# Last turn with dense products ahead of the keeping and layers handed over in quarters; first turn with two tables loaded later and the next selections ahead of the weights

## The chip, the cores and the metric

One core of one Trainium2 chip runs the whole program. The metric is device microseconds of one execution; the median of the kernel before is 378.13 us.

## What is computed

A recommendation tower on 2048 rows. Each row looks up one 128-wide vector in each of 26 tables; with its dense vector that makes 27 vectors. All 351 inner products of pairs go, with the dense vector taken twice, through three layers.

```
e = stack([tbl_0[ids[:, 0]], ..., tbl_25[ids[:, 25]]], axis=1)        # 2048 x 26 x 128
all_vecs = concatenate([dense[:, None, :], e], axis=1)                # 27 vectors a row
flat = einsum('bnd,bmd->bnm', all_vecs, all_vecs)[:, rows, cols]      # 351 pairs
h = concatenate([dense, flat, dense], axis=1)                         # 607
h = maximum(h @ W_top1 + b_top1, 0)                                   # 512
h = maximum(h @ W_top2 + b_top2, 0)                                   # 256
y = h @ W_top3                                                        # 2048 x 1
```

## The kernel before

**Tiling.** A turn is 256 rows, two tiles of 128; there are 8 turns (0 to 7). The order on each engine is the order in which the code is written, and semaphores join the engines. Sixteen tables (eighteen in turns 0, 3, 5 and 7) are fetched by GpSimd, one indirect DMA of 128 rows each, and turned on PE by `transpose_group` (`T` below), four tables to a bank. The other ten (five groups of two) are looked up on PE: VectorE writes a one-hot selection (`make_selection`, four pieces to a group, a ring of four), and `look_up` multiplies it with the table held in SBUF as a high and a low fp32r part. Three PSUM banks, `vec_ps`, go round. ScalarE (ACT) copies each result into `vecs` (`keep_looked_up`, `keep_group`, `keep_dense`).

**A tile.** `gram(turn, u, part)` makes the inner products of tile `u`, a quarter of the 128 rows in each of four parts; each product is 27x27 and four of them stand side by side in partitions 0, 32, 64 and 96. VectorE's `pick_products` transposes `gram_ps` in two steps into `gram_b` and copies the 351 wanted values; `tile_pairs` turns them on PE, `keep_pairs` (ACT) writes the high and `lower_pairs` (VectorE) the low part. Layer 1 has four outputs `o` of 128, layer 2 two; each product of two fp32 numbers is three fp32r matmuls. `relu1` (ACT) and `lower_h1` (VectorE) hand layer 1 over in two banks, `relu2` gives layer 2, `layer3` and `give_y` the result. The layers of a turn run in the look-ups of the next one.

**First turn.** SP queues tables 0 to 7, ids and weights, then tables 8 and 9 (640 KB each, used only in turn 1). PE runs `gram(0, 0, ...)` among the transposes of tile 1, `look_up(1, 0)`, `gram(0, 1, ...)`, `tile_pairs(0, 0)`. Ahead of `look_ups(1)` PE waits until `weights_lo` is 3, which is after the third subtraction of `split_weights` on VectorE. On ACT `keep_pairs(0, 0)` stands behind `keep_dense(1)`, which waits for the second `gram_made`.

**Last turn.** No later turn's look-ups stand beside its layers, so these run alone. `keep_running` is idle matmuls while PE would wait.

Of the kernel before, what the change touches and what calls it, by code (L numbers as in the profile page):

```python
# [36 lines left out]
def dlrm_tower(nc, dense_by_dim, ids_gather, ids_matrix, gather_tables, matrix_tables,  # L37
# [35 lines left out]
    QUARTER = Q // 4  # L73
    H1 = w1_dense.shape[1]
# [32 lines left out]
    with ctx:  # L107
# [49 lines left out]
        y_row = h2_t[0:1, 0, :]  # L157
        ident = sb("ident", [P, P])
# [12 lines left out]
        def h1_bank(turn, bank):  # L171
            return row_ps[:, :].rearrange("p (o b) -> p o b", b=UB) if turn == TURNS - 1 and bank == 1 else h1_ps[:, :, :]
# [43 lines left out]
        pairs_picked = sem("pairs_picked")  # L216
        pairs_made = sem("pairs_made")
# [6 lines left out]
        h2_kept = sem("h2_kept")  # L224
        y_made = sem("y_made")
# [20 lines left out]
        def dve_keeps(turn, k):  # L246

            return turn == TURNS - 1 and k >= len(groups_in(turn)) and k % 2 == 1
# [41 lines left out]
        y_rows = y.rearrange("(t b) o -> t o b", b=UB)  # L290
        TILE = [slice(u * P, (u + 1) * P) for u in range(U)]
# [6 lines left out]
        def _(sp):  # L298
# [40 lines left out]
            sp.dma_start(cols[:, :], columns[:, :]).then_inc(weights_in, 16)  # L339
            for m in range(8, NMT):  # L340
                table_to_low(m)
            for turn in range(1, TURNS):
                for g in looked_up_in(turn):
                    if turn > 1 or g > 0:
                        ids_to_ring(turn, g)
# [26 lines left out]
        def _(pe):  # L372
# [55 lines left out]
            def tile_pairs(turn, u):  # L428
                tile = turn * U + u
                pe.wait_ge(pairs_picked, tile + 1)  # L430
                wait_bank(pe, "X", turn, u)
# [5 lines left out]
            def products(out, w_hi, w_lo, x_hi, x_lo, start, stop):  # L437

                nc.tensor.matmul(out, w_hi, x_lo, start=start, stop=False, skip_group_check=True)  # L439
                nc.tensor.matmul(out, w_lo, x_hi, start=False, stop=False, skip_group_check=True)  # L440
                return nc.tensor.matmul(out, w_hi, x_hi, start=False, stop=stop, skip_group_check=True)  # L441

            def layer1_dense(turn, bank):
# [8 lines left out]
                for o in (2 * bank, 2 * bank + 1):  # L452
                    rows_o = slice(o * P, (o + 1) * P)
                    products(h1_bank(turn, bank)[:, o % 2, :], w1s_hi[:, rows_o], w1s_lo[:, rows_o], dense_hi[:, :], dense_lo[:, :],
                             o % 2 == 0, False)
# [9 lines left out]
            def layer1_pairs_of(turn, o):  # L465
                if o == 0:
                    pe.wait_ge(pairs_high, (turn + 1) * U)
                    pe.wait_ge(pairs_low, (turn + 1) * U)
                rows_o = slice(o * P, (o + 1) * P)
# [473 lines left out]
```

## Time and profile before

| | us |
|---|---|
| runs | 381.71, 378.13, 377.44 |
| median | 378.13 |
| the profiled execution | 378.57 |
| its span | 376.8 |
| PE busy in the span | 338.4 (90%) |
| VectorE, ACT, GpSimd busy | 257.2, 120.3, 261.8 |

The span is read by stretches of one engine's instructions in order of time. PE is the busy engine; where it is idle, the row behind the idle time names what ended it. "issue" means that the profile shows nothing that PE waited for. The records of fp32 matmuls come in pairs, so the 32 products of a `gram` part are 64 records.

### The profile page before, as it was taken

What the parts mean: (1) busy time and instruction counts of PE and PEld (TensorE: products, weight loads), DVE (VectorE), ACT (ScalarE), POOL (GpSimd) and SP (SyncE); (2) the same over time, 40 slices, a digit from 0 to 9 for tenths busy, and PEclk for the clock granted to TensorE, in tenths of its full rate; (3) what the DMA queues carried; (4) which work ended last, traced back from release to release, by engine and by line L of the source; (5) the groups of instructions that cost most, each with busy time, mean ns of one, the idle gap of its engine ahead of it and who ended that gap; (6) DMA issues with size and microseconds to landing.
All of it is one profiled execution on the core that took longest, in us unless ns stands there. A gap on an engine that the chain in (4) does not pass through costs nothing.

```text
span 376.8 us, 13800 instructions
## 1 busy us (share of the span) xinstructions
PE 338.4 (90%) x6302; PEld 311.7 (83%) x6302; DVE 257.2 (68%) x258; ACT 120.3 (32%) x201; POOL 261.8 (69%) x280
## 2 busy tenths in 40 slices
PE   0665767999999998999999999999999998999896
PEld 0665657998889987899989989898989997898795
DVE  3998839997759937594659937792869925851431
ACT  3676336222223240234223240423132330422212
POOL 6777778777777777777777777777777777776000
PEclk9999969999999999999999999999999999999999
DMA  6999953431423325232533325232433223121000
GB/s 186 247 243 243 216 143 107 107 83 51 127 80 85 79 57 136 71 79 54 123 86 80 83 58 131 75 78 57 122 85 93 68 76 104 52 56 52 4 3 0
DMA packets 18080, 36.55 MB, mean 97 GB/s; under 512 B 5638, under 2 KB 7310, under 8 KB 18022
## 3 DMA queue, kind: packets, MB, share of 16 engines
q0 software_dynamic: 8704, 17.84, 19.1%
q1 hardware_dynamic: 9302, 17.82, 18.6%
q8 instruction: 50, 0.82, 0.9%
q14 instruction: 8, 0.07, 0.1%
q10 hardware_dynamic: 16, 0.01, 0.0%
HBM read 35.64 MB, written 0.01 MB: 95 GB/s over the span
## 4 chain that ended last, share of the span: by engine, by line
PE 83%; DMA 6%; ACT 4%; issue 4%; DVE 2%; SPq 1%; ACTq 0%; DVEq 0%
PE vec_ps L391 20%; PE vec_ps L393 18%; PE gram_ps L423 13%; PE h_ps L439 8%; PE vec_ps L408 7%; PE h_ps L440 6%; PE h_ps L441 6%; DMA table_raw<-tbl 6%; PE h_ps L502 2%; ACT vecs L636 2%; PE vec_ps L433 1%; PE h_ps L497 1%; ACT vecs L652 1%; ACT table_hi L603 1%; DVE select L788 1%
## 5 line engine op out<-in xcount | busy, mean ns | idle before, releaser
L366 POOL DMA_INDIRECT rows<-tbl,index x272 | 260.9, 959 | 84.0 <-issue 81.4
L788 DVE TENSOR_TENSOR select<-ids,row_ps 125x1024 fp32r<-125x1024 int32 (+1 forms) x144 | 178.6, 1299 | 3.7 <-DMA ids<-ids_matrix 3.7
L391 PE MATMUL vec_ps<-select,table_hi 125*128 125x256 f32 x624 | 158.1, 293 | 21.4 <-DVE table_lo L771 15.9
L393 PE MATMUL vec_ps<-select,table_lo 125*128 125x256 f32 x624 | 153.8, 284 | 1.2 <-issue 1.2
L391 PEld LDWEIGHTS vec_ps<-select,table_hi 125*128 125x128 f32 x624 | 119.5, 192 | 27.5 <-issue 20.8
L393 PEld LDWEIGHTS vec_ps<-select,table_lo 125*128 125x128 f32 x624 | 120.3, 193 | 1.4 <-issue 1.4
L423 PE MATMUL gram_ps<-vecs 128*27 128x27 f32 x4096 | 54.3, 194 | 10.8 <-issue 7.6
L423 PEld LDWEIGHTS gram_ps<-vecs 128*27 128x27 f32 x4096 | 44.7, 105 | 23.0 <-issue 12.4
L636 ACT COPY vecs<-vec_ps 128x512 f32<-128x512 f32 x36 | 29.2, 811 | 96.0 <-PE vec_ps L393 96.0
L839 DVE STREAM_TRANSPOSE gram_b<-gram_ps 128x864 f32<-128x864 f32 x16 | 17.3, 1081 | 45.8 <-PE gram_ps L423 45.8
L652 ACT COPY vecs<-vec_ps 128x512 f32<-128x512 f32 (+1 forms) x69 | 41.7, 657 | 12.3 <-PE vec_ps L408 12.3
L807 DVE SCALAR_TENSOR_TENSOR h_lo<-h_ps,h_hi 128x512 fp32r<-128x512 f32 x15 | 10.4, 691 | 50.9 <-ACT h_hi L661 50.9
L408 PE MATMUL vec_ps<-ident,rows 128*128 128x128 f32 x272 | 39.4, 281 | 1.1 <-ACT vecs L652 0.6
L408 PEld LDWEIGHTS vec_ps<-ident,rows 128*128 128x128 f32 x272 | 31.2, 143 | 3.1 <-issue 2.8
L668 ACT ACTIVATE h_t<-h_ps,cols 128x256 f32<-128x256 f32 x16 | 6.7, 471 | 70.2 <-PE h_ps L441 70.2
L439 PE MATMUL h_ps<-pairs_lo,w1p_hi 118*128 118x256 f32 x90 | 26.2, 291 | 0.1
L441 PE MATMUL h_ps<-pairs_hi,w1p_hi 118*128 118x256 f32 x90 | 25.4, 282 | 0.0
L440 PE MATMUL h_ps<-pairs_hi,w1p_lo 118*128 118x256 f32 x90 | 25.3, 281 | 0.0
L661 ACT ACTIVATE h_hi<-h_ps 128x512 fp32r<-128x512 f32 x15 | 9.0, 598 | 45.5 <-PE h_ps L441 45.5
L439 PE MATMUL h_ps<-h_lo,w_hi 128*128 128x256 f32 x64 | 20.1, 314 | 0.1
L441 PE MATMUL h_ps<-h_hi,w_hi 128*128 128x256 f32 x64 | 18.5, 288 | 0.0
L440 PE MATMUL h_ps<-h_hi,w_lo 128*128 128x256 f32 x64 | 18.4, 287 | 0.0
(67 smaller groups left out, 280.3 us busy)
## 6 DMA issues: line engine op xcount, KB each, us to landing
ids<-ids_matrix SPq DMA_DIRECT2D x36, 240.0 KB
rows<-tbl,index POOLq DMA_INDIRECT x272, 2.6
table_raw<-tbl SPq DMA_DIRECT2D x6, 480.0 KB
table_raw<-tbl SPq DMA_DIRECT2D x4, 600.0 KB
dense_t<-dense_by_dim SPq DMA_DIRECT2D x8, 128.0 KB
w1p<-w_pairs SPq DMA_DIRECT2D x1, 672.0 KB
ids<-ids_matrix SPq DMA_DIRECT2D x36, 10.0 KB
w2s<-w SPq DMA_DIRECT2D x1, 512.0 KB
```

Of the source, the lines that this page charges most:

```text
L366: nc.gpsimd.indirect_dma_start(out=rows[r][:, v * D:(v + 1) * D], out_offset=None, in_=gather_tables[v][:, :], in_offset=bass.IndirectOffs ...
L391: nc.tensor.matmul(half, table_hi[m][:, c, :], chosen, start=c == 0 and i == 0, stop=False, skip_group_check=True)
L393: last = nc.tensor.matmul(half, table_lo[m][:, c, :], chosen, start=False, stop=c == STEPS[group] - 1, skip_group_check=True)
L408: last = nc.tensor.transpose(bank_of("T", turn, k)[:, i * P:(i + 1) * P], rows[r][:, v * D:(v + 1) * D], ident[:, :])
L423: last = nc.tensor.matmul(gram_ps[q * Q:q * Q + NV, j * PITCH:j * PITCH + NV], mine, mine, start=True, stop=True)
L439: nc.tensor.matmul(out, w_hi, x_lo, start=start, stop=False, skip_group_check=True)
L440: nc.tensor.matmul(out, w_lo, x_hi, start=False, stop=False, skip_group_check=True)
L441: return nc.tensor.matmul(out, w_hi, x_hi, start=False, stop=stop, skip_group_check=True)
L636: nc.scalar.copy(vecs[:, :, :, at:at + 2].rearrange("p u b m -> p (u b) m"), bank_of("M", turn, group)[:, :].rearrange("p (m b) -> p b m", ...
L652: nc.scalar.copy(vecs[:, u, :, place_of(group)], bank_of("T", turn, k)[:, 0:len(group) * P].rearrange("p (v b) -> p b v", b=P)).then_inc(k ...
L788: nc.vector.tensor_tensor(select[:, k % SELECT_RING, 0:half, :], ids[slot][:, i:i + 1, :].broadcast_to([KV, half, UB]), numbers, ALU.is_eq ...
L839: nc.vector.transpose(gram_b[:, 0:NV * PITCH], src[:, 0:NV, :])
```

## The change

In words, engine by engine:

- SP: ids of group 1 of turn 1 come ahead of tables 8 and 9, and these two wait for the first `gram_made`.
- First turn, PE: the parts of `gram(0, 0, ...)` are spread among the transposes of tile 1, and those of `gram(0, 1, ...)` among the halves of `look_up(1, 0)`.
- First turn, VectorE: the constants for `pairs_lo` and `pairs_hi` shrink to two memsets (ACT copies them out); selection (1, 1), `lower_pairs(0, 0)` and `pick_products(0, 1)` now stand ahead of `split_weights`. ACT: `raise_table(8)` and `(9)` stand behind `keep_pairs(0, 0)`.
- All turns: the products with the high part of the input come first (`with_high`), those with the low part behind them (`with_low`), and the wait for the low part moves with them.
- Last turn: `pick_products(7, 0)` ahead of the keeping, which goes to ACT but for one group; `layer1_dense(7, 0)` ahead of `gram(7, 1, 0)`, `layer3(6)` two gram parts later; the last pick is shared by VectorE and ACT (`pick_first`); `keep_running(10)` becomes the dense product of output 3; layer 1's outputs 2 and 3 are handed over singly; layer 2's two outputs are in two banks and kept by ACT and VectorE at once; layer 3 runs in four quarters of 64 columns and `y` is written from four partitions.

```
 # SP
+            ids_to_ring(1, 1)
+            sp.wait_ge(gram_made, 1)
             for m in range(8, NMT):
                 table_to_low(m)
...
 # PE, first turn
             gram(0, 0, 0)
+            transpose_group(0, n)
             gram(0, 0, 1)
-            transpose_group(0, n)
             transpose_group(0, n + 1)
             gram(0, 0, 2)
+            transpose_group(0, n + 2)
+            transpose_group(0, n + 3)
             gram(0, 0, 3)
-            for k in range(n + 2, 2 * n):
-                transpose_group(0, k)
-            look_up(1, 0)
-            for part in range(4):
-                gram(0, 1, part)
+            transpose_group(0, n + 4)
+            look_up_one(1, 0, 0)
+            gram(0, 1, 0)
+            look_up_one(1, 0, 1)
+            gram(0, 1, 1)
             tile_pairs(0, 0)
+            gram(0, 1, 2)
+            gram(0, 1, 3)
             pe.wait_ge(ones_ready, 2)
...
 # VectorE, first turn
             lower_dense(0)
             sum_weights()
+            make_selection(1, 1)
+            lower_pairs(0, 0)
+            pick_products(0, 1)
             split_weights()
-            make_selection(1, 1)
-            pick_products(0, 1)
-            lower_pairs(0, 0)
...
 # PE, last turn
+            layer1_dense(turn, 0)
+            gram(turn, 1, 0)
+            layer1_dense(turn, 1)
+            gram(turn, 1, 1)
             layer3(turn - 1)
-            gram(turn, 1, 0)
-            layer1_dense(turn, 0)
-            gram(turn, 1, 1)
-            layer1_dense(turn, 1)
             gram(turn, 1, 2)
             tile_pairs(turn, 0)
             gram(turn, 1, 3)
             pe.wait_ge(y_kept, turn)
             keep_running(20)
             tile_pairs(turn, 1)
-            keep_running(10)
+            layer1_dense_of(turn, 3)
             layer1_pairs(turn, 0)
             layer1_pairs(turn, 1)
-            layer2(turn)
-            layer3(turn)
+            last_layer2()
+            last_layer3()
...
+            def last_layer3():
+                for c, kept in enumerate((h2_kept, h2_kept_dve)):
+                    pe.wait_ge(kept, (TURNS - 1) * C2 + 1 if c == 0 else 1)
+                    for q in range(NQ):
+                        last = nc.tensor.matmul(h1_ps[q * Q:q * Q + 1, 0, 0:Y], w3s[:, c:c + 1],
+                                                h2_t[:, c, q * Y:(q + 1) * Y], start=c == 0, stop=c == C2 - 1)
+                last.then_inc(y_made, 1)
```

On VectorE, at the end of turn 0 and the start of turn 1, the kernel before has this (`TENSOR_TENSOR select` is a selection, `gram_b` and `pairs_b` a pick, `w1p_lo`, `w_lo` and `w1s_lo` the three of `split_weights`):

```order
L839 STREAM_TRANSPOSE gram_b<-gram_ps 128x864 [waits gram_made]
L840 STREAM_TRANSPOSE gram_b<-gram_ps 128x416
L843 COPY pairs_b<-gram_b 128x351 [waits gram_kept]
...
L819 TENSOR_TENSOR w1p_lo<-w1p,w1p_hi 118x1536 [waits weights_hi]
L819 TENSOR_TENSOR w_lo<-w2s,w_hi 128x1024 [waits weights_hi]
L819 TENSOR_TENSOR w1s_lo<-w1d,w1s_hi 128x512 [waits weights_hi]
L788 TENSOR_TENSOR select<-ids,row_ps 125x1024 [waits select_used,ids_in2]
...
L839 STREAM_TRANSPOSE gram_b<-gram_ps 128x864 [waits pairs_picked,gram_made]
```

The changed kernel has there, from the second selection of turn 1 on:

```order
L886 TENSOR_TENSOR select<-ids,row_ps 125x1024 [waits select_used] x3
L893 TENSOR_TENSOR pairs_lo<-vec_ps,pairs_hi 117x3x128 [waits pairs_high]
L937 STREAM_TRANSPOSE gram_b<-gram_ps 128x864 [waits pairs_picked,gram_made]
L940 STREAM_TRANSPOSE gram_b<-gram_ps 128x416
L945 COPY pairs_b<-gram_b 128x351 [waits gram_kept]
L917 TENSOR_TENSOR w1p_lo<-w1p,w1p_hi 118x1536 [waits weights_hi]
L917 TENSOR_TENSOR w_lo<-w2s,w_hi 128x1024 [waits weights_hi]
L917 TENSOR_TENSOR w1s_lo<-w1d,w1s_hi 128x512 [waits weights_hi]
```

The weights' subtractions have moved behind a pick that waits for the end of `gram(0, 1, 3)`. On PE the first matmul of turn 1 in the changed kernel still waits for them:

```order
L442 MATMUL gram_ps<-vecs 27x27 x32
L454 MATMUL vec_ps<-ident,pairs_b 117x128 [waits kept_act,pairs_picked]
L454 MATMUL vec_ps<-ident,pairs_b 117x128 x2
L442 MATMUL gram_ps<-vecs 27x27 x64
L410 MATMUL vec_ps<-select,table_hi 128x256 [waits kept_act,weights_lo,selected,weights_hi,ones_ready]
```

Two parts of gram now stand behind the pairs of tile 0, and the wait list of the next row is what it was. On PE in the last turn, from the last transpose of tile 1 on, the changed kernel has the rows below, where the kernel before has `layer3(6)` first and the gram right behind it:

```order
L427 MATMUL vec_ps<-ident,rows 128x128
L460 MATMUL h_ps<-dense_hi,w1s_hi 128x256 [waits h1_high,h1_low,dense_low,dense_high]
...
L442 MATMUL gram_ps<-vecs 27x27 [waits looked_kept,dense_kept,gram_kept,kept_dve,kept_act]
L442 MATMUL gram_ps<-vecs 27x27 x31
L460 MATMUL row_ps<-dense_hi,w1s_hi 128x256 [waits selected]
L461 MATMUL row_ps<-dense_hi,w1s_lo 128x256
L465 MATMUL row_ps<-dense_lo,w1s_hi 128x256
L442 MATMUL gram_ps<-vecs 27x27 x32
L568 MATMUL h_ps<-h_t,cols 1x256 [waits h2_kept]
```

## Rows read from the trace of the kernel before

**Rows 1.** The page, part 1: busy time and instructions of PE.
```profile
PE 338.4 (90%) x6302; PEld 311.7 (83%) x6302; DVE 257.2 (68%) x258; ACT 120.3 (32%) x201; POOL 261.8 (69%) x280
```

**Rows 2.** Stretches: us, busy by engine, granted clock, DMA share, GB/s.
```profile
44.00:47.80 3.80, 3.38 (x188) 2.91 (x189) 2.21 (x2) 1.24 (x4) 2.89 (x4) 1.00 0.99 225
47.80:51.50 3.70, 0.05 (x5) 0.00 (x0) 0.00 (x0) 0.40 (x2) 2.79 (x4) 0.81 0.74 203
51.50:55.00 3.50, 3.49 (x87) 3.35 (x86) 2.02 (x3) 0.81 (x2) 2.59 (x4) 0.50 0.33 98
114.50:160.50 46.00, 44.33 (x805) 41.16 (x804) 31.95 (x32) 12.24 (x23) 34.72 (x38) 0.96 0.33 85
```

**Rows 3.** Timeline of PE, first turn: start, us, instructions, idle before and its end.
```profile
44.26 1.83 PE L423 MATMUL gram_ps<-vecs 128*27 128x27 f32 x128 [1.50 <-ACT vecs L652]
...
51.51 1.40 PE L423 MATMUL gram_ps<-vecs 128*27 128x27 f32 x76 [3.66 <-issue]
...
62.27 1.75 PE L423 MATMUL gram_ps<-vecs 128*27 128x27 f32 x121 [0.79 <-issue]
```

**Rows 4.** DMA queues: packets, MB, share; whole span, then 48.8 to 50.2 us.
```profile
q8 instruction: 50, 0.82, 0.9%
...
q8 instruction: 1, 0.02, 5.8%
```

**Rows 5.** Timeline of ACT, PE and VectorE, 57 to 68 us.
```profile
64.07 0.71 ACT L625 COPY vecs<-dense_t 128x256 f32<-128x256 f32 x1 [3.10 <-PE gram_ps L423]
65.26 0.47 ACT L642 CAST pairs_hi<-vec_ps 117x384 fp32r<-117x384 f32 x1
66.05 0.39 PE L393 MATMUL vec_ps<-select,table_lo 125*128 125x256 f32 x1 [1.16 <-issue]
...
57.22 1.76 DVE L819 TENSOR_TENSOR w1p_lo<-w1p,w1p_hi 118x1536 fp32r<-118x1536 f32 x1 [0.96 <-ACT w1p_hi L616]
60.03 0.68 DVE L819 TENSOR_TENSOR w1s_lo<-w1d,w1s_hi 128x512 fp32r<-128x512 f32 x1
65.15 1.07 DVE L839 STREAM_TRANSPOSE gram_b<-gram_ps 128x864 f32<-128x864 f32 x1
67.48 0.55 DVE L795 TENSOR_TENSOR pairs_lo<-vec_ps,pairs_hi 117x384 fp32r<-117x384 f32 x1
```

**Rows 6.** Timeline of PE: start of the program, end of `look_up(1, 1)`.
```profile
11.47 0.55 PE L391 MATMUL vec_ps<-select,table_hi 125*128 125x256 f32 x1 [11.47 <-DVE table_lo L771]
15.66 0.41 PE L393 MATMUL vec_ps<-select,table_lo 125*128 125x256 f32 x1
...
69.58 0.49 PE L433 MATMUL vec_ps<-ident,pairs_b 128*117 128x128 f32 x3
```

**Rows 7.** Timeline of PE and VectorE, last turn, 353 to 366 us.
```profile
353.74 1.06 DVE L839 STREAM_TRANSPOSE gram_b<-gram_ps 128x864 f32<-128x864 f32 x1
355.45 0.73 PE L423 MATMUL gram_ps<-vecs 128*27 128x27 f32 x64 [1.15 <-DVE gram_b L840]
358.60 1.02 PE L423 MATMUL gram_ps<-vecs 128*27 128x27 f32 x64
...
360.73 2.66 PE L497 MATMUL h_ps<-h_hi,w_hi 128*128 128x256 f32 x20
363.66 1.43 PE L497 MATMUL h_ps<-h_hi,w_hi 128*128 128x256 f32 x10
365.16 0.36 PE L439 MATMUL h_ps<-pairs_lo,w1p_hi 118*128 118x256 f32 x1
```

**Rows 8.** Timeline of ACT and PE, last turn, 363 to 377 us.
```profile
363.94 0.48 ACT L642 CAST pairs_hi<-vec_ps 117x384 fp32r<-117x384 f32 x1 [3.29 <-PE vec_ps L433]
372.94 0.84 ACT L668 ACTIVATE h_t<-h_ps,cols 128x256 f32<-128x256 f32 x2 [2.63 <-PE h_ps L441]
373.83 1.02 PE L502 MATMUL h_ps<-h_t,cols 128*1 128x256 f32 x4 [0.99 <-ACT h_t L668]
374.89 0.36 ACT L673 COPY h_t<-h_ps 1x256 f32<-1x256 f32 x1 [1.11 <-PE h_ps L502]
```

More of the change, by code:

```diff
@@ L246, in dve_keeps @@
         def dve_keeps(turn, k):
-            return turn == TURNS - 1 and k >= len(groups_in(turn)) and k % 2 == 1
+            return turn == TURNS - 1 and k == len(groups_in(turn)) + 3
         def kept_count(on_dve, turn, k):
@@ L343, in _ @@
                 for g in looked_up_in(turn):
-                    if turn > 1 or g > 0:
+                    if turn > 1 or g > 1:
                         ids_to_ring(turn, g)
@@ L430, in tile_pairs @@
                 pe.wait_ge(pairs_picked, tile + 1)
+                if tile == TILES - 1:
+                    pe.wait_ge(first_picked, 1)
                 wait_bank(pe, "X", turn, u)
@@ L451, in layer1_dense, with layer1_dense_of @@
                     pe.wait_ge(h1_low, turn * BANKS1 + bank)
[L452 to L455, printed above, removed]
+                layer1_dense_of(turn, 2 * bank)
+                if turn < TURNS - 1 or bank == 0:
+                    layer1_dense_of(turn, 2 * bank + 1)
+            def layer1_dense_of(turn, o):
+                rows_o = slice(o * P, (o + 1) * P)
+                with_high(h1_out(turn, o), w1s_hi[:, rows_o], w1s_lo[:, rows_o], dense_hi[:, :],
+                          o % 2 == 0 or turn == TURNS - 1 and o == 3)
+                with_low(h1_out(turn, o), w1s_hi[:, rows_o], dense_lo[:, :], False)
             def layer1(turn, bank):
@@ L467, in layer1_pairs_of @@
                     pe.wait_ge(pairs_high, (turn + 1) * U)
+                rows_o = slice(o * P, (o + 1) * P)
+                out = h1_out(turn, o)
+                for c in range(NC):
+                    with_high(out, w1p_hi[:, c, rows_o], w1p_lo[:, c, rows_o], pairs_hi[:, c, :], False)
+                if o == 0:
                     pe.wait_ge(pairs_low, (turn + 1) * U)
-                rows_o = slice(o * P, (o + 1) * P)
                 for c in range(NC):
-                    last = products(h1_bank(turn, o // 2)[:, o % 2, :], w1p_hi[:, c, rows_o], w1p_lo[:, c, rows_o],
-                                    pairs_hi[:, c, :], pairs_lo[:, c, :], False, c == NC - 1)
-                if o % 2 == 1:
+                    last = with_low(out, w1p_hi[:, c, rows_o], pairs_lo[:, c, :], c == NC - 1)
+                if o % 2 == 1 or turn == TURNS - 1 and o == 2:
                     last.then_inc(h1_made, 1)
@@ L660, in relu1 @@
                 two = slice(2 * bank, 2 * bank + 2)
-                nc.scalar.activation(h1_hi[:, two, :], h1_bank(turn, bank), ACT.Relu).then_inc(h1_high, 1)
+                nc.scalar.activation(h1_hi[:, two, :], h1_ps[:, :, :], ACT.Relu).then_inc(h1_high, 1)
             def relu2(turn):
@@ L711, in _ @@
             raise_weights()
+            keep_dense(1)
+            keep_looked_up(1, 0)
+            keep_pairs(0, 0)
             raise_table(8)
             raise_table(9)
-            keep_dense(1)
-            keep_looked_up(1, 0)
-            act.wait_ge(ones_ready, 2)
-            keep_pairs(0, 0)
             for turn in range(1, TURNS - 1):
```

116 lines of the change are left out of this document (90 added, 26 removed).

## The prediction

> **What bounds the kernel now.** I read the page first, then the stretches, then the timelines of the two places that the change touches. The page has PE busy 90% of the span [rows 1]. A middle turn shows where the rest is: in 46.00 us PE is busy 44.33 at nearly full clock [rows 2]. So turns 1 to 6 are PE's own work, and only the ends of the program have room. In the first turn PE stands still 3.66 us in the middle of a gram part, with nothing that the profile names as its cause, and 0.79 us in another [rows 3]; a third such stop of 1.16 us falls just inside turn 1 [rows 5]. In the last turn PE, ACT and VectorE hand a short chain to each other [rows 7, 8].
>
> The 3.66 us need a cause, since the change aims at the traffic around them. The instruction queues moved 50 blocks, and PE has 2 x 6302 instructions, about 252 to a block [rows 1, 4]. One block moved between 48.8 and 50.2 us, inside the stop, and PE went on 1.3 us later, at 51.51 [rows 3, 4]. Just before, all DMA engines were 0.99 busy at 225 GB/s [rows 2]. I read the stop as PE's instructions coming late behind data, and the 0.79 and 1.16 us as the same under light traffic: a gram part is 64 records and as many weight loads, 128 instructions in some 0.8 us. The Trainium skill ("Runtime: NRT & Kernel Launch", section "Instruction fetch mechanics") says that instructions are fetched in blocks of 16 KiB by the sequencer's own DMA queue and that crossing a block is mostly hidden. The size agrees with the 0.02 MB row; that it is hidden does not agree with the row of 3.66 us. By that rule both stops that I still expect below would be 0, which is the second rival.
>
> **First turn, up to the end of `gram(0, 1, 3)`.** Up to the first gram at 44.26 nothing that PE waits for changes. Before, the last gram of the turn ends at 62.27 + 1.75 = 64.02, so 19.76 us later [rows 3]. Taken out: the stops 3.66 and 0.79, and what the clock cost. The clock was 0.50 from 51.5 to 55 after the long stop [rows 2]; at the start of the program, too, the first 20 records take from 11.47 to 15.66, 0.22 each, against 2.66 us for 20 of the same width, 0.13 each, at full clock [rows 6, 7]. So some 4.2 us run at the lower of the two levels, 1.2 GHz. Half of that time is lost: 2.1 us. Pure work is 19.76 - 3.66 - 0.79 - 2.1 = 13.2. The new order changes between gram and other matmuls some four to five times more, an estimated 0.1 us each: 0.4. Without stops gram would end at 44.26 + 13.6 = 57.9.
>
> Stops that stay: the same number of instructions stands ahead of the place of the 3.66 us stop, since each part and each group of transposes is as long as before. The traffic is what goes. From 44.0 to 51.5 the queues moved 3.8 x 225 + 3.7 x 203 = 1606 KB [rows 2], of which gathers are six of 64 KB; tables 8 and 9 are 1280 KB, so without them the queues of SP would be empty at about 44. I take a light-traffic stop of 0.9 (bounds 0 and 3.66). Then the first `gram_made` comes at about 50.8, and tables 8 and 9 move from some 52 to 58, while PE runs `gram(0, 1, ...)`. Its next crossings lie in the first quarter and near the start of the third; with queues filling again I take 0.8 in all, as the 0.79 [rows 3], bounds 0 and 3.66. **Gram ends at 57.9 + 0.9 + 0.8 = 59.6**, 4.4 us ahead of before.
>
> **First turn, the new wait.** The first matmul of turn 1 waits for the third subtraction of `split_weights`. Before, that ended at 60.03 + 0.68 = 60.71 [rows 5], ahead of the gram's end, and cost nothing. Now these stand behind `lower_pairs(0, 0)` and `pick_products(0, 1)`. The chain from the end of gram: ACT's `keep_dense(1)`, `keep_looked_up`, `keep_pairs(0, 0)`, from 64.02 to 65.26 + 0.47 = 65.73, so 1.7; `lower_pairs` 0.5 [rows 5]; the pick, 65.15 to 67.48, 2.3; the subtractions, 57.22 to 60.71, 3.5; with semaphores 0.2 that is **8.2 us in which PE does nothing**. It restarts at 59.6 + 8.2 = 67.8. A stop of 3.66 was enough for the clock to fall to its lower level [rows 2, 3], so it falls here, and look-up (1, 1) costs 32 x 0.12 = 3.8 at full rate and 2.1 more. Its end: 67.8 + 5.9 = 73.7. Before it ended at 69.6 [rows 6]; the third stop, 1.16, is in that, and should go, since instructions arrive in the 8.2 us. **First turn: +4.1 us.** The copies of the constants on ACT fall where it waits for transposes; table 8 is raised later but used some 20 us after; the ids and `dense_t` queued on SP behind the tables land about when gram ends, cover of about a microsecond that would be paid if they came later. The selections ahead of the weights gain nothing while PE stands at the weights.
>
> **Turns 1 to 6.** Same matmuls, high parts first. A wait for a low part can only shorten, but idle time in a turn is 1.67 us of 46 [rows 2], mostly stops like the above, which move with the order. I take 0, bounds -1 and +1.
>
> **Last turn.** (a) Gram(7, 1, 0) waited for VectorE's second transpose: the pick started at 353.74 after three groups kept, and gram at 355.45 with 1.15 idle [rows 7]. Now the pick starts at about 351.1, as soon as gram(7, 0, 3) ends, and the bound is the last group kept, about 354.3: 1.1 earlier. Inside it, `layer1_dense(7, 0)` costs nothing, 0.9 us taken out of the later row; three products of output 3 (0.4) go too; `layer3(6)`, 1.0, comes in. That makes 1.1 + 0.9 + 0.4 - 1.0 = 1.4 us. But one of the four parts already took 1.02 instead of 0.7, a small stop for instructions [rows 7], and denser gram makes it longer: I take 0.5 off, leaving 0.9. (b) The shared pick shortens VectorE's copy by some 0.4, but `keep_running(20)`, 2.6 us, stands ahead of `tile_pairs(7, 1)` as before [rows 7]: 0. (c) `layer1_pairs` started at 365.16, after the low part; now it waits for the high part alone, 363.94 + 0.48 = 364.42 [rows 7, 8], and `keep_running(10)`, 1.43, is gone: 0.6. (d) Outputs handed over singly remove the short gap inside layer 2: 0.3. (e) `relu2` by two engines at once: of 0.84 us [rows 8] one half, 0.35. (f) Layer 3: four records of 256 columns take 1.02 [rows 8]. Now there are sixteen of 64: one behind the other that is the same, 0 gained; side by side, at the pace of gram's 128 records of 27 columns in 1.83 us [rows 3], it is 16 x 64 / 27 x 14 ns = 0.5. I take the second, as these, too, lie in four quarters of the partitions: 0.5. (g) Copying 64 columns in place of 256, of 0.36 [rows 8]: 0.1. **Sum: 0.9 + 0.6 + 0.3 + 0.35 + 0.5 + 0.1 = 2.75 us gained**; bounds 1.8 and 3.4.
>
> **Sum.** +4.1 - 2.7 = +1.4 us against the profiled execution's 378.57, so 380.0; that one lies 0.4 above the median of the runs, 378.13, and I give the time on the median's scale: **379.5 us**. A difference of about 1%, 3.8 us, is what a measurement of this kernel can tell from no change.
>
> **Rivals.** *Tables 8 and 9 collide with the second gram.* They now move just while PE runs it; a stop like the one of 3.66 us returns there, with its half-rate stretch, in place of the 0.8 us that I allow: +3.66 - 0.8 + 2.1 = 5.0 more, 384.5 us. For it: that stop arose under saturated queues. Against: gram is thinned by look-ups there, and at the light traffic of the middle turns, share 0.33, the stops are small [rows 2]. It decides once the stops there exceed 3.2 us, clock included. Chance 0.2. *No stop is left.* Gram ends at 57.9 and the last turn gives 3.3: +2.4 - 3.3 = -0.9, 377.2 us. For it: middle turns run many parts with little idle time; against: 0.79 and 1.16 under light traffic [rows 3, 5]. Chance 0.2. *The clock does not fall or the wait is half hidden*, because the chain behind gram is shorter than its rows: each saves 2 us or more; with no stops besides, 374 us. Against it: every link is a row above, and one shorter stop was enough. Chance 0.1. *The change does not do what it says at the end*: `keep_running(20)` fixes (b), layer 3 runs serially, and the last turn gives 1.8: 380.4, inside my own range.
>
> **How the numbers follow.** My forecast, 378.3 to 381.5, has 0.5. The range of 8 in 10 reaches from the second rival's lower half to most of the first: 376.0 to 383.8. Faster by over 1% (under 374.4) needs the third rival: 0.09. Slower by over 1% (over 381.9) is the first rival and the edge of mine: 0.23. Within 1%: 0.68.
>
> **What would show it.** PE idle about 8 us at about 60 us, ended by VectorE's `w1s_lo`, and granted clock 0.50 behind it; no stop over 1.5 us in the first tile's gram; DMA quiet from 45 to 51 and full from 52 to 58; start of turn 1's second look-up some 4 us later than before, and the same distance kept up to turn 7; from the last gram to the end of the span about 2 us less than now. I am wrong if PE does not wait for the weights, if the last turn gives over 4 us, or if the middle turns change by more than 1 us.

## The result: 1.6% slower at first, 0.6% slower in a second measurement

| | median, us | kernel before, same chip | ratio | 95% interval | span of the profiled execution |
|---|---|---|---|---|---|
| changed kernel | 385.33 | 377.79 | 1.016 | 1.012 to 1.020 | 382.9 |
| the same, a second time | 381.61 | 378.17 | 1.006 | 1.002 to 1.011 | 379.8 |

The first measurement lies above the predicted range (376.0 to 383.8) and the second inside it. The medians are of all executions; ratios and intervals here and below leave out those in a slower state, a single one of 722.41 us of split_early among them. The two intervals do not overlap, so a part of the difference belongs to the chip or the loading and not to the code; the next table shows where it lies in the two profiled executions. It cuts each profiled span at three rows: the first gram of the program, the end of `look_up(1, 1)`, and the first transpose of turn 7. Times are us.

| | first gram starts | first gram to end of look-up (1, 1) | from there to turn 7's transposes | from those to the end | span |
|---|---|---|---|---|---|
| before | 44.3 | 25.3 | 281.4 | 25.8 | 376.8 |
| changed | 46.4 | 33.9 | 280.6 | 22.1 | 382.9 |
| changed, second time | 46.1 | 33.5 | 277.9 | 22.3 | 379.8 |

The last turn gains 3.8 us and the first turn loses 8.6 (3.5 and 8.2 in the second trace). The other two columns are not the work of the edits as far as the runs show: the middle turns have one edit, the high parts first, and no kernel isolates it, but they differ by 2.7 us between two executions of the same code. The rows at which the stretches are cut, where no other fence shows them, are these (before, before, changed):

```profile
350.97 2.38 PE L408 MATMUL vec_ps<-ident,rows 128*128 128x128 f32 x18
363.32 0.59 PE L433 MATMUL vec_ps<-ident,pairs_b 128*117 128x128 f32 x3
80.27 0.49 PE L454 MATMUL vec_ps<-ident,pairs_b 128*117 128x128 f32 x3
```

The second of them is `tile_pairs(7, 1)`, which is used further below. Of the 3.1 us between the two executions of the changed kernel, 2.7 are in the middle turns.

### The profile page after: what moved, and what is told of

Same layout as the page of the kernel before. It is cut to its first block, busy times and chain, and to the rows that moved or that the text cites. A ratio compares the mean times of both kernels' runs of the same rounds, so it can differ in the third digit from the quotient of the medians.

```text
span 382.9 us, 13792 instructions
## 1 busy us (share of the span) xinstructions
PE 338.6 (88%) x6304; PEld 313.5 (82%) x6304; DVE 254.7 (67%) x256; ACT 122.8 (32%) x206; POOL 261.2 (68%) x280
## 4 chain that ended last, share of the span: by engine, by line
PE 82%; DMA 6%; issue 6%; ACT 4%; DVE 1%; SPq 1%; ACTq 0%; DVEq 0%
PE vec_ps L410 20%; PE vec_ps L412 19%; PE gram_ps L442 13%; PE h_ps L460 7%; PE vec_ps L427 7%; DMA table_raw<-tbl 6%; PE h_ps L465 6%; PE h_ps L461 6%; PE h_ps L568 2%; ACT vecs L713 2%; PE vec_ps L454 1%; PE h_ps L563 1%; ACT vecs L729 1%; ACT table_hi L673 1%; DVE select L886 1%
## 5 line engine op out<-in xcount | busy, mean ns | idle before, releaser
L410 PE MATMUL vec_ps<-select,table_hi 125*128 125x256 f32 x624 | 162.1, 298 | 29.7 <-ACT table_hi L673 11.9
L412 PE MATMUL vec_ps<-select,table_lo 125*128 125x256 f32 x624 | 157.7, 289 | 0.0
L410 PEld LDWEIGHTS vec_ps<-select,table_hi 125*128 125x128 f32 x624 | 123.2, 197 | 34.7 <-issue 28.0
L412 PEld LDWEIGHTS vec_ps<-select,table_lo 125*128 125x128 f32 x624 | 124.1, 199 | 0.9 <-issue 0.9
L460 PE MATMUL h_ps<-pairs_hi,w1p_hi 118*128 118x256 f32 x90 | 23.6, 292 | 0.2 <-ACT pairs_hi L719 0.2
L461 PE MATMUL h_ps<-pairs_hi,w1p_lo 118*128 118x256 f32 x90 | 22.7, 281 | 0.0
L460 PEld LDWEIGHTS h_ps<-pairs_hi,w1p_hi 118*128 118x128 f32 x90 | 16.9, 188 | 0.7 <-ACT pairs_hi L719 0.4
L461 PEld LDWEIGHTS h_ps<-pairs_hi,w1p_lo 118*128 118x128 f32 x90 | 17.1, 190 | 0.0
L893 DVE TENSOR_TENSOR pairs_lo<-vec_ps,pairs_hi 117x384 fp32r<-117x384 f32 x16 | 8.8, 549 | 12.2 <-ACT pairs_hi L719 12.2
L460 PE MATMUL h_ps<-h_hi,w_hi 128*128 128x256 f32 x60 | 16.6, 307 | 0.0
```

The source lines that it names most:

```text
L410: nc.tensor.matmul(half, table_hi[m][:, c, :], chosen, start=c == 0 and i == 0, stop=False, skip_group_check=True)
L412: last = nc.tensor.matmul(half, table_lo[m][:, c, :], chosen, start=False, stop=c == STEPS[group] - 1, skip_group_check=True)
L460: nc.tensor.matmul(out, w_hi, x_hi, start=start, stop=False, skip_group_check=True)
```

## The profile after

The page of the changed kernel, part 1 (busy time, share, instructions), the granted clock of part 2, and the instruction queue of part 3:

```profile
PE 338.6 (88%) x6304; PEld 313.5 (82%) x6304; DVE 254.7 (67%) x256; ACT 122.8 (32%) x206; POOL 261.2 (68%) x280
...
PEclk9998897589999999999999999999999999999999
...
q8 instruction: 50, 0.82, 0.9%
```

PE does the work of [rows 1] in the same busy time; all that was added is idle time. The dip of the clock to 0.5 is at the end of the first turn. PE's timeline there (start, us, rows, idle time before and what ended it):

```profile
46.37 0.73 PE L442 MATMUL gram_ps<-vecs 128*27 128x27 f32 x64 [1.48 <-ACT vecs L729]
...
50.73 0.30 PE L442 MATMUL gram_ps<-vecs 128*27 128x27 f32 x12 [1.22 <-issue]
...
63.44 1.91 PE L442 MATMUL gram_ps<-vecs 128*27 128x27 f32 x124 [4.08 <-issue]
73.92 0.55 PE L410 MATMUL vec_ps<-select,table_hi 125*128 125x256 f32 x1 [8.58 <-issue]
```

And the stretches around it (us, then busy time of PE, of the weight load, VectorE, ACT and GpSimd, granted clock, DMA share, GB/s):

```profile
44.00:51.00 7.00, 4.19 (x207) 3.21 (x205) 0.76 (x1) 5.24 (x10) 5.17 (x7) 1.00 0.26 74
52.90:59.30 6.40, 6.40 (x172) 5.88 (x169) 6.20 (x8) 3.37 (x4) 4.88 (x6) 1.00 0.85 195
59.30:63.40 4.10, 0.06 (x4) 0.00 (x0) 1.67 (x2) 0.00 (x0) 3.19 (x4) 0.88 1.01 224
63.40:65.80 2.40, 1.91 (x124) 1.69 (x124) 0.00 (x0) 0.00 (x0) 1.79 (x3) 0.50 1.06 235
65.80:73.90 8.10, 0.00 (x0) 0.01 (x1) 6.19 (x7) 3.95 (x5) 6.27 (x7) 0.50 0.27 68
73.90:80.30 6.40, 6.38 (x33) 6.40 (x34) 3.32 (x3) 0.00 (x0) 4.87 (x6) 0.57 0.19 45
```

Three things are to be seen. The stop of 3.66 us in the first gram is gone and 1.22 us is left, with the queues quiet. Instead the *second* gram stops for 4.08 us, four records in, with the DMA engines full: tables 8 and 9 are moving then. And then PE does nothing for 8.2 us (the row says 8.58 from the last record's modelled end; ACT's copy that waits for this gram starts at 65.81, so I put gram's end at about 65.75, an estimate) and comes back at the half clock. What it waits for is named "issue" on PE; VectorE's timeline shows the third subtraction of `split_weights` ending at 73.02 + 0.69 = 73.71, 0.2 us ahead of PE:

```profile
67.48 0.56 DVE L893 TENSOR_TENSOR pairs_lo<-vec_ps,pairs_hi 117x384 fp32r<-117x384 f32 x1 [6.51 <-ACT pairs_hi L719]
67.96 1.07 DVE L937 STREAM_TRANSPOSE gram_b<-gram_ps 128x864 f32<-128x864 f32 x1
70.22 1.75 DVE L917 TENSOR_TENSOR w1p_lo<-w1p,w1p_hi 118x1536 fp32r<-118x1536 f32 x1
73.02 0.69 DVE L917 TENSOR_TENSOR w1s_lo<-w1d,w1s_hi 128x512 fp32r<-128x512 f32 x1
```

The chain is link for link the one that was forecast from [rows 5]. The last turn on PE, the answer to [rows 7, 8]:

```profile
360.83 2.43 PE L427 MATMUL vec_ps<-ident,rows 128*128 128x128 f32 x18
...
364.03 0.73 PE L442 MATMUL gram_ps<-vecs 128*27 128x27 f32 x64
...
368.62 2.65 PE L563 MATMUL h_ps<-h_hi,w_hi 128*128 128x256 f32 x20
371.11 0.49 PE L454 MATMUL vec_ps<-ident,pairs_b 128*117 128x128 f32 x3
...
380.09 0.40 PE L556 MATMUL h_ps<-h_t,cols 128*1 128x64 f32 x16 [0.51 <-ACT h_t L769]
```

## The experiments

In what follows, the *first stretch* is the table's second column (first gram to the end of look-up (1, 1)), the *middle* its third and the *last stretch* its fourth. Two questions are asked: which edits make the first stretch 8.6 us longer, and which make the last one 3.8 us shorter. Theory A, the prediction's, puts the first on the position of `split_weights`. Theory B, its first rival, puts it on tables 8 and 9 being moved onto the second gram. Four groups of edits follow. Kernels that share a chip are compared with the same runs of the kernel before.

**The weights ahead of the pick.** VectorE's subtractions go up by two steps, all else as changed.

```
             make_selection(1, 1)
+            split_weights()
             lower_pairs(0, 0)
             pick_products(0, 1)
-            split_weights()
```

> The changed kernel with one move: on VectorE split_weights stands right behind the selection (1, 1), ahead of lower_pairs(0, 0) and pick_products(0, 1). Theory (the weights behind the pick hold PE up): the idle stretch of 8.2 us ahead of look-up (1, 1) and the half-rate stretch of some 2 us behind it go, and at most 1.5 us come back because selection (1, 2) starts behind the pick: 375 to 377 us. Rival (PE is held by something else there, the selections or the banks): idle time of over 5 us stays and the time stays above 382 us.

Measured: 377.05 us, before 379.06, ratio 0.993 (0.989 to 0.997); first stretch 27.1. One line turns the change from a loss into a gain: 6.8 us off the first stretch, as the theory had it (the time is at the upper edge of what was expected). PE's timeline has no idle time at the weights any more:

```profile
61.62 1.83 PE L442 MATMUL gram_ps<-vecs 128*27 128x27 f32 x124 [3.60 <-issue]
...
66.42 0.58 PE L412 MATMUL vec_ps<-select,table_lo 125*128 125x256 f32 x1 [2.02 <-issue]
```

The stop of 3.60 in the second gram is still there, and one of 2.02 came in the look-up, perhaps for a block that used to arrive during the 8 us wait. So theory A explains the larger part and B is a cause of its own.

**When tables 8 and 9 are queued.** Three places, each an edit of SP alone. Later, at the second `gram_made`:

```
-            sp.wait_ge(gram_made, 1)
+            sp.wait_ge(gram_made, 2)
```

> The changed kernel with one number: SP waits for the second gram_made, not the first, before it queues tables 8 and 9. Theory (traffic delays PE's instructions): the stop of 4.1 us inside gram(0, 1, 2) shrinks to 1 us or less, gram ends some 3.5 us earlier, and the time falls to 381 to 382.5 us. Rival (gram parts outrun the instruction supply whatever the traffic): the stop stays over 3 us and the time within 1 us of the changed kernel.

Measured: 388.09 us, before 379.06, ratio 1.024 (1.020 to 1.027); first stretch 39.0. The stop in the second gram is gone, as theory B has it: its 128 records run in one piece from 57.69, and the DMA share is 0.24 there (57.34 to 59.34). The time is worse all the same, through a step that I had overlooked: SP's queue runs in order, and `dense_t` for tile 1 and more ids are queued behind the tables. They now waited for the second gram too, and ACT with them, then VectorE, then PE (SP's, ACT's and PE's rows):

```profile
59.68 1.39 SPq L332 DMA_DIRECT2D table_raw<-tbl  x4
61.18 0.35 SPq L327 DMA_DIRECT2D dense_t<-dense_by_dim  x1
```

```profile
69.47 0.70 ACT L702 COPY vecs<-dense_t 128x256 f32<-128x256 f32 x1 [13.65 <-DMA dense_t<-dense_by_dim]
```

```profile
77.58 0.55 PE L410 MATMUL vec_ps<-select,table_hi 125*128 125x256 f32 x1 [18.24 <-issue]
```

The wait grew from 8 to 18 us. The prediction had named this cover ("about a microsecond that would be paid if they came later"); here it was spent, and ten more.

Earlier, as in the kernel before:

```
-            ids_to_ring(1, 1)
-            sp.wait_ge(gram_made, 1)
             for m in range(8, NMT):
...
-                    if turn > 1 or g > 1:
+                    if turn > 1 or g > 0:
```

> The changed kernel with SP's order of before: tables 8 and 9 queued at once behind the weights. Theory (traffic delays the instructions): the stop moves back to the first tile's gram, from 1.2 to over 3 us, and the one in the second tile's gram falls from 4.1 to under 1.5 us; the time stays within 1.5 us of the changed kernel, since one stop takes the other's place. Rival (the traffic doesn't matter): both stops keep their places and lengths.

Measured: 382.81 us, before 379.06, ratio 1.009 (1.005 to 1.013); first stretch 31.2. The stop in the second gram vanishes and that in the first grows from 1.22 to 2.77 (over 3 was expected):

```profile
51.92 0.39 PE L439 MATMUL gram_ps<-vecs 128*27 128x27 f32 x12 [2.77 <-issue]
...
61.41 1.90 PE L439 MATMUL gram_ps<-vecs 128*27 128x27 f32 x128
```

The stop goes where the tables go, though not with its whole length: the first stretch is 2.7 shorter than in the changed kernel. Last, they are queued behind everything else that turn 1 needs soon (`dense_t`, the ids of groups 2 and 3), and still behind both grams:

```
-            sp.wait_ge(gram_made, 1)
-            for m in range(8, NMT):
-                table_to_low(m)
             for turn in range(1, TURNS):
                 for g in looked_up_in(turn):
+                    if turn == 1 and g == 4:
+                        sp.wait_ge(gram_made, 2)
+                        for m in range(8, NMT):
+                            table_to_low(m)
```

> The changed kernel, but SP queues tables 8 and 9 behind the second gram_made and also behind dense_t and the ids of groups 2 and 3 of turn 1, just ahead of those of group 4. Theory (traffic makes the stop; the 18 us of the kernel with the tables only later came from dense_t queued behind them): the stop in gram(0, 1, 2) is under 1 us, the wait for the weights is 8.2 us, and the time is 3.5 to 5 us below the changed kernel on this chip. Rival (tables so late delay turn 1): PE waits for group 4's tables and the gain is under 2 us.

Measured: 378.23 us, before 378.17, ratio 0.998 (0.994 to 1.002), where the changed kernel has 1.006 on the same chip; first stretch 29.3, so 4.2 less than the 33.5 of the changed kernel there. The second gram runs in one piece, under a mean DMA share of 0.47 (0.33 up to 57.57, 0.79 in the two parts behind it), and the 8 us wait is untouched (timeline of PE, then the stretch ahead of the gram's end):

```profile
57.62 1.95 PE L443 MATMUL gram_ps<-vecs 128*27 128x27 f32 x128
...
67.74 0.55 PE L411 MATMUL vec_ps<-select,table_hi 125*128 125x256 f32 x1 [8.17 <-issue]
```

```profile
53.00:59.60 6.60, 6.40 (x280) 5.57 (x278) 6.56 (x8) 2.05 (x3) 5.12 (x5) 1.00 0.47 134
```

Theory B has its number: 4.2 us. The rival was priced at 5.0 over a forecast that held a stop of 0.8 already, so 5.8 against no stop at all.

**Both undone.** The whole first turn as before, the rest as changed (SP, PE, ACT and VectorE in the old order; on PE for instance):

```
             gram(0, 0, 0)
-            transpose_group(0, n)
             gram(0, 0, 1)
+            transpose_group(0, n)
             transpose_group(0, n + 1)
...
```

> The changed kernel with the whole first turn of before on SP, PE, ACT and VectorE; the last turn and the order of high and low parts are the changed ones. Theory: the last turn gives 3.8 us by the two traces, the rest nothing: 373.5 to 374.5 us, ratio about 0.990. Rival (the last turn's gain needs the later start or is partly noise, and the new order of products costs in the middle turns): 376 us or more.

Measured: 375.45 us, before 379.06, ratio 0.989 (0.981 to 0.996); first stretch 23.8. Without its first turn the change is a gain of 1.1%, a microsecond short of what was expected.

Both mended instead, that is the edit of tables_last and that of split_early together (no further line):

> The kernel tables_last with split_weights right behind selection (1, 1) as well. Theory (two separate faults of the first turn): both idle stretches go and the time is 12 to 14 us below the changed kernel on this chip, 1.5 to 2% below the kernel before. Rival (the two hide each other, or the gram simply runs into the next late instructions): under 10 us below the changed kernel.

Measured: **373.88 us**, before 378.17, ratio 0.987 (0.980 to 0.994); first stretch 24.2. It has the lowest ratio of the study, though its interval and that of old_first overlap almost whole: 1.3% below the kernel before, and on the same chip 7.7 us below the changed one. The 12 to 14 us that were expected there did not come, and the outcome is on the side of the rival (under 10 us). Its first turn is no better than the old one (first stretch 24.2 against old_first's 23.8 and 25.3 before): the larger part of its gain is the last turn, 3.5 of the 4.6 us between the spans. What is left in the first is this (PE, VectorE):

```profile
58.92 1.89 PE L443 MATMUL gram_ps<-vecs 128*27 128x27 f32 x128
64.54 0.35 PE L411 MATMUL vec_ps<-select,table_hi 125*128 125x256 f32 x1 [3.73 <-issue]
```

```profile
63.55 0.69 DVE L918 TENSOR_TENSOR w1s_lo<-w1d,w1s_hi 128x512 fp32r<-128x512 f32 x1
```

Gram ends at 60.81 and the weights at 64.24. With both faults gone gram is so early that the weights are late again, by 3.7 us.

**Taking the wait for the weights away.** PE's look-up (1, 1) does not use the weights. In the next kernel the wait stands at their first use, in layer 1:

```
+                if turn == 0 and bank == 0:
+                    pe.wait_ge(weights_hi, 3)
+                    pe.wait_ge(weights_lo, 3)
...
-                if turn == 1:
-                    pe.wait_ge(weights_hi, 3)
-                    pe.wait_ge(weights_lo, 3)
```

> The changed kernel with PE's wait for the weights moved from ahead of look-up (1, 1) to ahead of layer1_dense(0, 0), the first matmuls that read them; VectorE's order is the changed one. Theory (it is the place of PE's wait that makes a late split_weights dear): the stretch of 8.2 us goes; PE then waits up to 5 us for selection (1, 2), which VectorE makes behind split_weights; look-up (1, 2) starts some 6 us earlier than in the changed kernel, and the time is 4 to 6.5 us below it, 375 to 378 us. Rival (VectorE's order alone decides): PE waits the same 8 us one look-up later and the time falls by under 2 us.

Measured: 379.24 us, before 379.25, ratio 0.999 (0.994 to 1.003), where 375 to 378 was expected; first stretch 27.0, down by 7 from the changed kernel's; but the middle is 285.4, 4.8 longer than in its profile, with 5.8 us of stops named "issue" against 3.2 there. The 8 us wait is gone (below), and half or more of what it gave is given back behind it. A cut at the first row of turn 1's own `tile_pairs` (111.36 here, 118.93 in the changed kernel) divides the 4.8: from the end of look-up (1, 1) to that row it takes 40.9 us in place of 38.7, so 2.3 us are lost in turn 1, and the other 2.6 in turns 2 to 6, whose code is the same. From that row on, the fourteen traces spread from 239.3 to 244.5 us.

```profile
60.52 2.06 PE L442 MATMUL gram_ps<-vecs 128*27 128x27 f32 x124 [3.69 <-issue]
...
72.04 0.36 PE L410 MATMUL vec_ps<-select,table_hi 125*128 125x256 f32 x1 [0.69 <-DVE select L886]
```

Then that edit together with tables_last's, and the subtractions put into turn 1, behind selection (1, 2) and the low part of the pairs:

```
-            split_weights()
             for turn in range(1, TURNS):
...
+                if turn == 1:
+                    split_weights()
```

> The kernel tables_last with PE's wait for the weights at their first use, and with split_weights on VectorE behind selection (1, 2) and lower_pairs(0, 1). In the kernel best PE still stood 3.7 us for the weights. Theory: no stop of over 2 us between the first gram and turn 1's layer 1, 2 to 3.5 us below best, 370.5 to 372 us. Rival (VectorE is short of time in turn 1): the 3.7 us come back as waits for selections (1, 3) and the time stays within 1 us of best.

Measured: 378.79 us, before 379.25, ratio 0.995 (0.990 to 0.999); first stretch 22.8, the middle 287.3. The expectation failed. The first stretch is 1.4 shorter than best's and the middle 7.4 longer. The cause in the trace is ACT's order: `raise_table(8)` and `(9)` stand ahead of `keep_looked_up(1, 1)`, and both wait for tables that now come late; PE waits behind ACT:

```profile
66.78 1.26 ACT L674 CAST table_hi<-table_raw 125x1280 fp32r<-125x1280 f32 x1 [5.41 <-DMA table_raw<-tbl]
70.22 1.26 ACT L674 CAST table_hi<-table_raw 125x1280 fp32r<-125x1280 f32 x1 [2.17 <-DMA table_raw<-tbl]
```

```profile
72.20 0.39 PE L411 MATMUL vec_ps<-select,table_hi 125*128 125x256 f32 x1 [3.66 <-ACT vecs L714]
```

In best, PE's wait for the weights hides that. The row accounts for 3.66 of the 7.4 us. Behind it PE is at the lower clock from 73 to 76 us (granted 0.50), which costs an estimated half of these 3 us. Together that is nearly the 5.4 us by which best2 is longer than best from the end of look-up (1, 1) to turn 1's own `tile_pairs` (67.61 to 112.09 and 69.94 to 109.02); the other 2.0 lie in turns 2 to 6, within the spread given above. Best and best2 ran on different chips, so their whole times are not compared.

And best2 with PE's first turn in the order before the change (the parts of gram not spread):

```
-            transpose_group(0, n + 2)
-            transpose_group(0, n + 3)
             gram(0, 0, 3)
-            transpose_group(0, n + 4)
-            look_up_one(1, 0, 0)
-            gram(0, 1, 0)
-            look_up_one(1, 0, 1)
-            gram(0, 1, 1)
+            for k in range(n + 2, 2 * n):
+                transpose_group(0, k)
+            look_up(1, 0)
+            for part in range(4):
+                gram(0, 1, part)
```

> The kernel best2 with PE's order of the first turn as before: two gram parts together, all transposes, look_up(1, 0) whole, four gram parts in a row. Theory (spread parts leave time for instructions): from the first gram to the end of look-up (1, 1) it takes 1 to 2.5 us longer, with stops of 0.5 to 1.2 us inside the second tile's gram. Rival (the spreading is worth nothing once the traffic is gone): within 0.5 us there.

Measured: 378.67 us, before 379.25, ratio 0.996 (0.992 to 1.000); first stretch 19.9, 2.9 less than best2's, and the middle 1.2 more. Both the theory (1 to 2.5 longer) and its rival (within 0.5) failed. So spreading gram gains nothing in itself; with the tables out of the way the old order is the shorter one in the first stretch, and by 1.0 us still at turn 1's own `tile_pairs`, since PE then waits 4.97 us for ACT in place of 3.66. By the whole time the two cannot be told apart (378.79 and 378.67).

**The last turn.** Best, with layer 3 and `y` as before the change: two products of 256 columns into one partition, one row copied and written.

```
-                    for q in range(NQ):
-                        last = nc.tensor.matmul(h1_ps[q * Q:q * Q + 1, 0, 0:Y], w3s[:, c:c + 1],
-                                                h2_t[:, c, q * Y:(q + 1) * Y], start=c == 0, stop=c == C2 - 1)
+                    last = nc.tensor.matmul(h1_ps[0:1, 0, :], w3s[:, c:c + 1], h2_t[:, c, :], start=c == 0, stop=c == C2 - 1)
...
-                nc.scalar.copy(h2_t[:, 0, 0:Y], h1_ps[:, 0, 0:Y]).then_inc(y_kept, 1)
+                nc.scalar.copy(y_row, h1_ps[0:1, 0, :]).then_inc(y_kept, 1)
...
-                act.dma_start(y_quarters[TURNS - 1, :, :], h2_t[0:P:Q, 0, 0:Y]).then_inc(y_out, 16)
+                act.dma_start(y_rows[TURNS - 1, :, :], y_row).then_inc(y_out, 16)
```

> The kernel best with layer 3 of the last turn as in the kernel before: two matmuls of 256 columns, a copy of one row, y written from one partition. Prediction's term of 0.6 us for quarters: 0.6 us slower than best. Rival from the two traces, where from the first matmul of layer 3 to the end of the span it was 2.97 us before and 2.81 us after, because the write of y from four partitions takes longer to issue and to land: 0.2 us slower than best.

Measured: 375.31 us, best 373.88 on the same chip, before 378.17; ratio 0.990 (0.986 to 0.994). The intervals of the two overlap. Their last stretches are 22.2 and 22.3: no gain of the quarters is seen in the whole stretch. From layer 3's first row to the end of the span best takes 2.7 us and this kernel 2.9, near the 0.2 of the rival and not the prediction's 0.6; the rest of the stretch is 0.3 shorter here, in rows that the edit does not touch. The rows say why; first best, then the kernel with layer 3 whole:

```profile
369.46 0.40 PE L557 MATMUL h_ps<-h_t,cols 128*1 128x64 f32 x16 [0.51 <-ACT h_t L770]
...
370.17 0.60 ACTq L776 DMA_DIRECT2D y<-h_t  x1
```

```profile
372.50 1.02 PE L556 MATMUL h_ps<-h_t,cols 128*1 128x256 f32 x4 [0.51 <-ACT h_t L768]
...
373.96 0.21 ACTq L774 DMA_DIRECT2D y<-h_t  x1
```

The sixteen small records do run side by side (0.40 us, where four wide ones take 1.02), but issuing a write from four partitions takes 0.60 in place of 0.21, and so most of the 0.6 gained is spent again.

Best2, with the pick of (7, 0) moved behind the loop that keeps the groups in the last turn, as it stood before:

```
-            pick_products(turn, 0)
...
+            pick_products(turn, 0)
```

> The kernel best2 with one move in the last turn: pick_products(7, 0) behind the group that VectorE keeps, as in the kernel before. Read from the last turn's transposes to the end of the span, 22.0 to 22.3 us in eight traces. Prediction's term (a) says that the early pick brings gram(7, 1, 0) forward: here that stretch grows by 0.5 to 1.1 us. Rival (the keeping alone sets it): it stays at 22.2.

Measured in a single execution: 380.39 us, span 378.6, last stretch 23.6 against best2's 22.2. The early pick is worth 1.4 us of the 3.8 (0.5 to 1.1 were expected), as far as one execution shows; 1.3 of it lies ahead of `tile_pairs(7, 1)`. Gram (7, 1, 0) again waits for VectorE's second transpose:

```profile
357.76 1.07 DVE L938 STREAM_TRANSPOSE gram_b<-gram_ps 128x864 f32<-128x864 f32 x1
```

```profile
359.48 0.73 PE L443 MATMUL gram_ps<-vecs 128*27 128x27 f32 x64 [1.26 <-DVE gram_b L941]
```

**The changed kernel once more**, on the chip of tables_last and best:

> The changed kernel itself, on the chip of the next three. Both theories: slower than the kernel before by 1.2 to 2.0%, with the wait of 8.2 us for the weights and a stop of 3.5 to 4.5 us inside gram(0, 1, 2).

Measured: 381.61 us, ratio 1.006 (1.002 to 1.011), where 1.012 to 1.020 was expected. The second gram stopped for 3.95 us and the first stretch is 33.5, the last 22.3. What the change does is the same both times; what differs is the middle, with 0.9 us of "issue" stops here and 3.2 in the first trace.

## Why the prediction was right and wrong, step by step

- **The new wait: right.** 8.2 us worked out from rows; 8.17 in the rows of tables_early and tables_last, and the same in the changed kernel, from about 65.75 to 73.92, ended by `w1s_lo`. Undoing that one order (split_early) took 6.8 us off the stretch.
- **The clock behind it: right.** Look-up (1, 1) was put at 5.9 us at the lower level; it took 6.35.
- **The stop in the first gram: right**, 1.22 for 0.9 inside its bounds.
- **"With queues filling again I take 0.8 in all": this step failed.** It measured 4.08 and 3.95. The first rival's mechanism was the one that happened, and I gave it 0.2. tables_early and tables_later move the tables away and the stop with them, tables_last removes it and 4.2 us. Of the rival's own terms the stop was right (3.66 for 3.95) and the 2.1 us of half clock behind it too large: the 4.2 leave 0.3 for it, as the clock falls in the wait for the weights anyway. The reason that I gave against the rival (gram is thinned by look-ups there) does not hold: two parts, 128 records, still stand together behind `tile_pairs(0, 0)`, and that is where PE stood; and thinning is no cover, since in tables_early the spread parts of the first gram stopped for 2.77 us. Full DMA queues beside a dense gram was the very thing that I had read from [rows 2 to 4] as costing 3.66 us. In the trace of the changed kernel one instruction block moved between 60.6 and 62 us, while SP's queue (q1) had most of the engines:

```profile
q1 hardware_dynamic: 177, 0.25, 85.6%
...
q0 software_dynamic: 14, 0.03, 10.6%
...
q8 instruction: 1, 0.02, 6.0%
```

  PE went on at 63.44, some 1.4 us behind the end of that window, as in the kernel before (1.3). In steps of half a microsecond the blocks start at 48.0, 51.5 and 60.5 in the changed kernel, which is 1.6, 5.1 and 14.1 us behind its first gram, and at 46.5, 50.5 and 54.5 in tables_last, 1.6, 5.6 and 9.6 behind: the third came 4.5 us later while tables 8 and 9 moved. So the stop follows the tables by experiment, and these times bear out late instructions as its cause; a second cause beside them is not ruled out. The Trainium skill ("DMA: Bandwidth & Descriptors", section "Queues, rings and completion order") says that each engine goes round among the queues that have work, a packet at a time; these rows agree with one small block waiting its turn among large packets, though no row shows the turns themselves. The Trainium skill's rule that crossing a block of instructions is mostly hidden ("Runtime: NRT & Kernel Launch", section "Instruction fetch mechanics"), the one on which the rival of no stops rested, does not agree with 4.08 and 3.95 us in the two traces of the changed kernel, 3.60 in split_early and 3.69 in wait_moved.
- **The first turn's sum.** +4.1 was forecast and +8.6 measured, and 8.2 in the second trace. The 4.5 us between: gram's end came 19.4 us behind its start and not 15.3 (3.3 from the second stop, 0.3 from the first, the slower two parts behind it at the half clock among the rest), and the look-up took 0.45 more.
- **The last turn: mechanism right, size off.** 2.75 was forecast, 3.8 measured, in all traces within 22.0 to 22.3 us. It lies in (a): from turn 7's first transpose to `tile_pairs(7, 1)` 12.35 us became 10.28, 2.1 gained where (a) and (b) said 0.9. The half microsecond taken off for denser instruction traffic was hardly paid: three of the four parts show no stop, and one took 0.90 where before one took 1.02. The pick alone gives 1.4, by one execution. Up to layer 1, (c), 0.78 for 0.6. Layer 1 and 2, (d) and (e), 0.75 for 0.65. Layer 3, (f) and (g), 0.16 for 0.6: I took the records rightly (0.40 for 0.5), and left out that the write of `y` is issued from four partitions.
- **Turns 1 to 6: right that the change does nothing there** (-0.8 in the first pair of traces); wrong that they stay within 1 us. In the ten traces that run that part alike but for the order of high and low parts they take 277.9 to 283.2.
- **The start.** 2.1 us of the 6.1 in the first pair of spans are ahead of the first gram, where I had counted 0. The first gram of the experiments' traces starts between 43.5 and 46.75 us, in no order that follows an edit: old_first, with the first turn of before, starts it at 45.8. 0.9 us of the 2.1 are there by PE's first stop in this part (row at 28.74 before, 29.60 changed). Behind it the clock differs: after a stop of 3.55 us PE came back at the lower level in the changed kernel, and before it had stayed at the higher one after 3.31:

```profile
34.64 0.35 PE L391 MATMUL vec_ps<-select,table_hi 125*128 125x256 f32 x1 [3.31 <-DVE table_lo L771]
```

```profile
35.74 0.55 PE L410 MATMUL vec_ps<-select,table_hi 125*128 125x256 f32 x1 [3.55 <-DVE table_lo L869]
```

In sum, the stated 1.4 us grew by 4.5 (mostly the second stop), by 2.1 (start) and shrank by 1.1 (last turn) and 0.8 (middle): 6.1, the difference of the spans. Start and middle together are +1.3 us in that pair and -1.7 in the second trace (+1.8 and -3.5), and with that the second measurement came into the range. That is luck and not the forecast: the first turn's loss was 8.2 us there too, twice the 4.1 forecast.

## What to carry to other kernels

A burst of loads that is put off lands on something else: before moving it, look at which dense run of small instructions it will meet, and at every transfer that is queued behind it on the same queue. Work that only the next stage needs, such as splitting weights, should not stand behind the chain that runs while that stage could already start, or the stage should not wait for it before its first use. A change of many edits is worth cutting in two: here what lies outside the first turn is a gain of 1.1% alone, and the first turn's half, with two faults mended, only equals the old order. When a stop is taken away, follow the engines on to the next stage: in wait_moved and best2 most of what the first stretch won was lost again in turn 1 and behind it.

## What the runs showed of the hardware that I had not expected

- Dense gram parts stopped for 2.6 to 4.1 us in seven traces where the DMA share had been 0.93 to 1.02 in the 2 us ahead (the longest at 0.98 to 1.02), mostly for 0.8 to 1.4 at a share of 0.2 to 0.4, and in the second gram of tables_last, best and tables_later not at all. When a wait goes, a later block can be late in its place: the look-up behind the second gram stopped for 2.02 us in split_early and 2.84 in best2, where the changed kernel had no such stop.
- The same idle time does not always lower TensorE's clock. At one place of the program it stayed at its higher level (granted 1.00) after 3.31 us in the kernel before and had fallen to 0.50 after 3.31 in best2_pe_old, as after 3.11 in best2 and 3.55 in the changed kernel; in old_first, after 3.83, it fell only about 1 us into the work behind. The second of the two rows with 3.31:

```profile
35.09 0.55 PE L411 MATMUL vec_ps<-select,table_hi 125*128 125x256 f32 x1 [3.31 <-DVE table_lo L866]
```

- A write of the same 256 values takes 0.21 us to issue from one partition and 0.60 from four.
- Kernels whose middle turns are alike differ there by 5 us from one profiled execution to another, of which the stops named "issue" (0.9 to 4.2 us in all) explain the larger part. A gain of 1 us can't be read from a whole span; it can from a stretch whose rows repeat, as the last turn's do.
